# Two entries exchanged in VectorE's order at the end of the early expert tiles

**Trace summary.** How to read it: one execution, slowest core, us unless ns; L and a number is a source line. 1 busy time by engine, 2 the same in 40 slices (tenths; PEclk the granted TensorE clock), 3 DMA queues, 4 the chain that set the end, 5 groups by cost and what they waited for, 6 DMA issues and landing times.

```text
span 862.8 us, 19421 instructions
## 1 busy us (share of the span) xinstructions
PE 815.6 (95%) x6910; PEld 657.3 (76%) x6911; DVE 583.4 (68%) x1359; ACT 274.0 (32%) x550; POOL 305.1 (35%) x425
## 2 busy tenths in 40 slices
PE   7988899999999999999999899989999999999995
PEld 3476677677677677677677677778899999999994
DVE  6978778888888888888888864945334444444442
ACT  1322413424524524424434233331212222222220
POOL 8101513423733723713713625634222222222222
PEclk9969999999999999999999899999999999999998
DMA  8999997100100100100100142935545555555540
GB/s 255 266 303 292 311 301 202 49 2 3 66 9 3 69 6 5 71 2 5 47 2 10 42 166 82 329 123 177 209 148 179 183 174 179 175 180 173 176 155 0
DMA packets 69721, 110.62 MB, mean 128 GB/s; under 512 B 5261, under 2 KB 54287, under 8 KB 69648
## 3 DMA queue, kind: packets, MB, share of 16 engines
q1 hardware_dynamic: 66240, 101.17, 38.3%
q0 software_dynamic: 3408, 8.46, 2.6%
HBM read 66.94 MB, written 43.58 MB: 128 GB/s over the span
## 4 chain that ended last, share of the span: by engine, by line
PE 87%; DVE 6%; issue 2%; ACT 2%; POOL 1%; DMA 1%; POOLq 0%; SPq 0%; DVEq 0%; ACTq 0%
PE bank L877 16%; PE bank L866 16%; PE bank L756 7%; PE bank L768 6%; PE bank L788 6%; PE bank L799 6%; PE bank L566 5%; PE bank L718 4%; PE bank L682 4%; PE bank L734 4%; PE bank L575 2%; PE bank L710 2%; PE bank L604 2%; PE bank L596 2%; DVE cc L1302 1%
## 5 line engine op out<-in xcount | busy, mean ns | idle before, releaser
L1162 POOL TENSOR_TENSOR rstd<-vare,minus_half 128x1 f32<-128x1 f32 x96 | 56.1, 587 | 268.6 <-DVE vare L1427 268.1
L866 PEld LDWEIGHTS bank<-xsT,fc 128*128 128x128 f32 x1248 | 146.7, 194 | 2.7 <-issue 1.0
L866 PE MATMUL bank<-xsT,fc 128*128 128x128 f32 x1248 | 147.5, 277 | 0.7 <-issue 0.7
L1048 ACT ACTIVATE relu<-bank 128x512 f32<-128x512 f32 x78 | 46.3, 598 | 201.1 <-PE bank L866 190.6
L877 PE MATMUL bank<-pj,act 128*128 x416 | 94.5, 380 | 1.2 <-issue 1.0
L1418 DVE TENSOR_TENSOR sm<-bank,upto 128x512 f32<-128x512 f32 x128 | 79.4, 683 | 19.8 <-PE bank L682 19.8
L877 PEld LDWEIGHTS bank<-pj,act 128*128 128x128 f32 x416 | 77.0, 190 | 11.5 <-issue 2.1
L1217 POOL TENSOR_TENSOR mrstd<-mvare,minus_half 128x1 f32<-128x1 f32 x39 | 22.1, 568 | 161.7 <-DVE mvare L1606 161.7
L756 PE MATMUL bank<-n1T,w1s 128*128 128x256 f32 x256 | 68.4, 390 | 2.9 <-ACT hT L1000 2.4
L788 PE MATMUL bank<-n1T,w1s 128*128 128x256 f32 x256 | 68.5, 391 | 1.0 <-ACT hT L1017 0.6
L1598 DVE COPY token<-xs 128x1 int32<-128x1 int32 x39 | 6.0, 154 | 90.9 <-PE bank L877 90.8
(11 more groups left out here) (236 smaller groups left out, 1459.8 us busy)
## 6 DMA issues: line engine op xcount, KB each, us to landing
fc<-in_fc SPq DMA_DIRECT2D x39, 1024.0 KB, 5.1
routed_rows<-empty SPq DMA_DIRECT2D x64, 520.0 KB, 9.9
pj<-in_pj SPq DMA_DIRECT2D x8, 1024.0 KB, 11.8
xs<-routed_rows SPq DMA_DIRECT2D x39, 130.0 KB, 2.1
x<-in_x SPq DMA_DIRECT2D x8, 512.0 KB, 3.8
xT<-in_xT SPq DMA_DIRECT2D x7, 512.0 KB, 4.8
w1s<-in_w SPq DMA_DIRECT2D x1, 1024.0 KB, 7.2
w2s<-in_w SPq DMA_DIRECT2D x1, 1024.0 KB, 9.5
```

Source lines behind the costliest of these rows:

```text
L866: last = nc.tensor.matmul(h_bank[n][:, chunk(f)], fc[:, s, k, chunk(4 * n + f)], xsT[:, k, :], start=(k == 0), stop=(k == KT - 1))
L1048: nc.scalar.activation(relu[:, n], src[:], ACT.Relu).then_inc(M["relu"].sem, 1)
L1162: nc.gpsimd.tensor_tensor(rstd[:, n, c], vare[:, n, c], minus_half[:], ALU.pow)\
```

**Timings so far.**

| | before |
|---|---|
| median of 3 runs | 860.31 us |
| profiled execution | 864.61 us |
| its span in the profile | 862.8 us |
| PE busy | 815.6 us (95%) |
| DVE busy | 583.4 us (68%) |
| ACT busy | 274.0 us (32%) |
| POOL busy | 305.1 us (35%) |
| share of PE in the chain that ended last | 87% |
| mean granted TensorE clock | 0.98 of full speed |

**Reference program.**

```python
x = layernorm(x + decoder_layer(x))
# mixture of experts: 8 experts, 256 -> 1024 -> 256
logits = einsum('btd,ed->bte', x, router_w)
mask = one_hot(argmax(softmax(logits)), 8)
h = square(relu(einsum('btd,edh->ebth', x, expert_fc)))
out_e = einsum('ebth,edh->ebtd', h, expert_proj)
x = layernorm(x + einsum('ebtd,bte->btd', out_e, mask))
```

**Change tried.** In VectorE's last list the square of tile 8 and the finish of tile 7 change places. The loop that follows is as it was; its first entries on VectorE are the square of tile 9 and the finish of tile 8.

```diff
@@ DVE_LAST
     ("m_square", 2, 0), ("c_choose", 7, 0), ("m_finish", 1, 0), ("d_count", 7, 0), ("d_tiles", 7, 0),
     ("m_square", 3, 0), ("m_finish", 2, 0), ("m_square", 4, 0), ("m_finish", 3, 0), ("m_square", 5, 0),
     ("m_finish", 4, 0), ("m_square", 6, 0), ("m_finish", 5, 0), ("m_square", 7, 0), ("m_finish", 6, 0),
-    ("m_square", 8, 0), ("m_finish", 7, 0),
+    ("m_finish", 7, 0), ("m_square", 8, 0),
 ]
```

**After the run.** The kernel now needs 0.57% more time.

The changed kernel takes 866.18 us, the median of 15 runs (861.0 to 872.18), against 860.75 us for the kernel before, timed again in 15 runs beside it. The ratio is 1.0057 with a 95% interval of 1.0031 to 1.0085: 4.9 us slower, and between 2.7 and 7.3 us.

A forecast was written before the change was run, and what follows sets the result against it. The prediction took TensorE to bound the kernel at a granted clock of 1.00. One stall of 2.7 us at the loop's entry gave 860.3 + 2.7 = 863.0 us, with a range from 859.0 to 866.5.

The forecast's parts named there:

- TensorE bounds the kernel here and has no slack behind it: Hand-over from early tiles to loop: TensorE busy 19.48 of 20.00 us; the 30 tiles behind cannot give a stall back.
- the up product of tile 9 would start 2.7 us late, once: At loop entry, TensorE's product waits for the later square, starting near 633.9 instead of 631.22 us; 2.7 us idle.
- The sum of finish and square by their durations before: On VectorE, tile 7's finish ends at 633.23 us; tile 8's first square then runs from about 633.15 to 633.85.
- 2.7 us is the whole sum: Whole kernel: only the single stall of TensorE counts, 860.3 + 2.7 = 863.0 us, 0.3% slower.
- a fall of the clock would cost 7.9 us, a whole tile at half rate: Behind the stall, clock 0.50 for one tile doubles its 7.93 us, giving 870.9 us; chance of slower 0.07.

**Why the prediction was right, and which term it left out.**

The change puts the square of tile 8, which frees the banks that TensorE's up product of tile 9 writes, behind the finish of tile 7 on VectorE, which adds the residual and normalizes. The kernel became 4.9 us slower (2.7 to 7.3): 866.18 us against 860.75. The main cause is one stall of TensorE at the entry of the loop, with the half clock that follows it. TensorE waits 3.28 us for the square, where it waited 0.52 us, and then runs the up product of tile 9 partly at a granted clock of 0.50, in 5.44 us instead of 3.81 us.

- **That TensorE bounds the kernel here and has no slack behind it.** Right. From 650 to 850 us it is busy for 200.00 of 200.00 us before and after, and from the up product of tile 10 to the end it is 224.3 us before and 224.2 us after. With the same exchange made at two neighbouring tiles the kernel took 871.79 us, 8.9 us more than before (5.5 to 12.1), and over the tiles concerned it was 9.54 us against 4.39 us for one exchange. Nothing was given back.
- **That the up product of tile 9 would start 2.7 us late, once.** Right: 3.28 - 0.52 = 2.76 us. The sum of finish and square by their durations before was good to 0.1 us. With the first half of the square left in its place, only the second half of the product waited, for 0.64 us, and the kernel took 862.74 us, 1.6 us more than before (-0.7 to 3.9).
- **That 2.7 us is the whole sum.** This step failed. The clock was held at 1.00 in the sum and appeared only as the unlikely way to a slower end. It fell behind the stall in both traces of the changed kernel, and behind both stalls of the kernel with two exchanges. The missing term is 5.44 - 3.81 = 1.63 us, which makes the sum 4.39 us, or 865.1 us from the measured 860.75.
- **That a fall of the clock would cost 7.9 us, a whole tile at half rate.** The mechanism was right and the size was not. The low clock lasted from about 629.5 to 633 us, less than the one up product, and the cost is the 1.63 us of that product. It was far cheaper than supposed, and more likely: the forecast gave a slower end a chance of 0.07, and the fall came in both traces of the changed kernel.
- **The forecast as such**, 863.0 us in a range of 859.0 to 866.5, within 1%. The measured 866.18 lies in the range, 0.3 us below its upper end. It lies so far up by the missing term and by the scatter of the runs, which is larger (857.0 to 865.96 for the kernel before). That it stayed inside with a term of 1.63 us missing is in part luck.

That the slow product is the clock's doing, and the clock the idle time's, is shown by two runs, with one trace each. With 13 filler matmuls, whose results nobody uses, in the place of the stall, and the product starting as late as with the change, it took 3.81 us at a clock of 1.00. With VectorE's order of before and TensorE alone made to wait, the idle time was 4.06 us and the product took 5.29 us at a mean clock of 0.69. The Trainium skill, page "TensorE: Matmul & The Clock Gate", section "HAM oscillation", tells of kernels whose waits let the clock fall, so that the next matmuls start at the lower rate; the traces here agree, with 0.50 behind each idle time of 3.27 to 4.06 us at this place, though in one of the five the first microsecond of the product still ran at 1.00. Behind shorter idle times both outcomes are seen: of 14 of 2.10 to 2.19 us in the first stage of the eight traces, two were followed by a clock of 0.50 and twelve by 1.00.

What stays open is the difference between the 4.39 us found in the stretch and the 4.9 us of the whole, which is well inside the interval. The kernel with the filler matmuls took 4.1 us more (2.0 to 6.3) where its stretch has 2.75, also inside its interval. So the two parts of the cost are known from the traces and not from the times.

**What to carry to other kernels.**

Where two engines work through fixed lists, an entry that waits must not stand ahead of one that the other engine needs sooner: here a square that was ready was held up by a finish that had to wait for TensorE's next product. When such a change makes TensorE idle for 3.3 us or more, as here, add to the idle time what the next product loses at half the clock, here 1.5 to 1.6 us. And when two profiled executions end at the same time, compare the stretch that the change touches before saying that nothing happened: here a lead of 4.56 us, most of it gained in the first 105 us beside a higher granted clock, hid 4.39 us lost between 626 and 635 us.

**What the runs showed of the hardware.**

- Behind idle times of TensorE of 3.27 (second trace of the change), 3.28, 3.27 and 3.50 (two exchanges) and 4.06 us the granted clock fell to 0.50 each time, five of five, although the engine had worked almost without a gap for 8 us or more until then. The fall came between the last 0.3 us of the idle time and about 1 us into the next product. Behind waits of 0.37 us (with fillers) and 0.64 and 0.91 us in the same part of the kernel it stayed at 1.00.
- Between these lies a wait that did either. In the first stage each of the eight traces has an idle time of 2.19 us ahead of L779, and six have one of 2.10 to 2.13 us a little later. Behind two of these 14 the clock fell to 0.50, behind the others it stayed at 1.00. The lines are the stretch right behind an idle time of 2.19 us, first in the kernel with the split square, then in the kernel before, with the granted clock third from the end:

```profile
97.64:100.64 3.00, 3.00 (x8) 2.47 (x9) 3.00 (x3) 0.38 (x1) 3.00 (x2) 0.50 1.10 266
100.32:103.32 3.00, 3.00 (x15) 2.69 (x16) 3.00 (x3) 0.38 (x1) 3.00 (x2) 1.00 1.07 316
```

- The price in the five was nearly the same each time: the up product took 5.29 to 5.44 us instead of 3.73 to 3.81 us. It did not depend on the DMA beside it, which moved from 28 to 206 GB/s in the slow products and 293 GB/s in a fast one.
- In the one trace with them, matmuls whose results nobody uses kept the clock at 1.00, and the product began no later for them (3.65 us behind the turn of the rows, and 3.67 without them), since TensorE had to wait anyway.
- A wait of TensorE placed ahead of its reads of expert numbers was followed by 1.52 us of issue before the product: 4.06 us of idle time, where the release came 2.54 us after the array's last work (628.00 to 630.54).
